# Graph layer: weighted one-hots made three steps earlier, the last group over its two filled tiles, the last node tiles in banks of their own

**Profiler page.** How to read it: one execution, slowest core, us unless ns; L and a number is a source line. 1 busy time by engine, 2 the same in 40 slices (tenths; PEclk the granted TensorE clock), 3 DMA queues, 4 the chain that set the end, 5 groups by cost and what they waited for, 6 DMA issues and landing times.

```text
span 1063.5 us, 22610 instructions
## 1 busy us (share of the span) xinstructions
PE 792.6 (75%) x5574; PEld 632.1 (59%) x5674; DVE 888.7 (84%) x2439; ACT 774.4 (73%) x3877; POOL 749.9 (71%) x811
## 2 busy tenths in 40 slices
PE   4557887877787777777777877777877777877774
PEld 4545776665565655655655655655665665665563
DVE  4656999888888888888888888888888888888885
ACT  2437997777777777777777777777777777777783
POOL 2177777777777777777777777777777777777750
PEclk9878999999999999999999999999999999999997
DMA  7675333333333333333333333333333333333210
GB/s 191 174 212 144 91 91 93 91 87 89 90 82 91 90 84 91 88 86 91 89 83 93 88 84 91 89 84 92 85 86 93 83 88 92 80 91 93 66 48 14
DMA packets 96810, 100.20 MB, mean 94 GB/s; under 512 B 43662, under 2 KB 71819, under 8 KB 96728
## 3 DMA queue, kind: packets, MB, share of 16 engines
q0 software_dynamic: 25120, 51.50, 19.1%
q1 hardware_dynamic: 65328, 44.90, 15.3%
q10 hardware_dynamic: 6328, 3.42, 1.2%
HBM read 88.12 MB, written 11.63 MB: 94 GB/s over the span
## 4 chain that ended last, share of the span: by engine, by line
POOL 65%; issue 22%; DVE 4%; SPq 3%; PE 3%; ACT 2%; DMA 1%; POOLq 0%; ACTq 0%; DVEq 0%
POOL a_src L544 65%; SPq L407 1%; DVE ps_h L379 1%; ACT junk L339 1%; SPq L417 1%; PE ps_h L774 1%; DMA dst_table<-tab_dst 1%; DVE tab_rest L963 1%; DVE tab_dst L969 0%; DVE cn L371 0%; PE ps_c L774 0%; DMA src_table<-tab_src 0%; DVE z L374 0%; DVE y L384 0%; PE ps_c L356 0%
## 5 line engine op out<-in xcount | busy, mean ns | idle before, releaser
L544 POOL DMA_INDIRECT a_src<-src_table,src_idx x782 | 742.9, 950 | 279.3 <-issue 279.0
L356 PE MATMUL ps_c<-a_src,ident 128*128 128x512 f32 x392 | 218.7, 640 | 180.1 <-DMA a_src<-src_table,src_idx 172.8
L339 ACT ACTIVATE junk<-ps_c 128x128 bf16<-128x128 f32 x784 | 206.1, 277 | 185.8 <-PE ps_c L848 185.6
L339 ACT ACTIVATE junk<-ps_h 128x128 bf16<-128x128 f32 x784 | 210.0, 306 | 22.2 <-ACT fin L689 17.4
L379 DVE SCALAR_TENSOR_TENSOR ps_h<-ps_h,rstd,beta_bc 128x128 f32<-128x128 f32 x784 | 220.6, 349 | 0.1
L366 PE MATMUL ps_h<-mid,z 128*128 128x128 f32 x1568 | 210.0, 278 | 7.8 <-DVE y L384 1.5
L366 PEld LDWEIGHTS ps_h<-mid,z 128*128 128x128 f32 x1568 | 210.1, 195 | 5.8
L867 PE MATMUL ps_o<-seg,y 128*128 128x64 f32 x1568 | 198.2, 270 | 4.6 <-DVE y L384 4.6
L867 PEld LDWEIGHTS ps_o<-seg,y 128*128 128x128 f32 x1568 | 192.5, 193 | 4.8 <-DVE y L384 4.8
L356 PEld LDWEIGHTS ps_c<-a_src,ident 128*128 128x128 f32 x392 | 59.2, 190 | 215.8 <-issue 177.2
L339 ACT ACTIVATION_READ_ACCUMULATOR junk<-ps_h 128x1 f32 x784 | 186.1, 238 | 0.0
(11 more groups left out here) (150 smaller groups left out, 623.1 us busy)
## 6 DMA issues: line engine op xcount, KB each, us to landing
dst_bc<-dst_dram SPq DMA_DIRECT2D x98, 252.0 KB
a_src<-src_table,src_idx POOLq DMA_INDIRECT x782
win<-dst_table SPq DMA_DIRECT2D x196, 31.5 KB
dst_table<-tab_dst SPq DMA_DIRECT2D x12, 384.0 KB, 2.9
src_table<-tab_src SPq DMA_DIRECT2D x12, 256.0 KB, 3.4
out<-fin ACTq DMA_DIRECT2D x23, 128.0 KB, 1.9
x_all<-in_x SPq DMA_DIRECT2D x3, 768.0 KB, 11.2
x_all<-in_x SPq DMA_DIRECT2D x1, 512.0 KB, 8.6
```

The lines of the kernel that those rows point to most:

```text
L339: ins = nc.scalar.activation(junk[:, which, junk_buf, t, :], bank[:, t, :], ACT.Square, accum_out=sums[:, t:t + 1])
L356: nc.tensor.matmul(bank[:], ident[:], a_src[:, slot, :, :], start=True, stop=True)
L544: nc.gpsimd.indirect_dma_start(out=dest, out_offset=None, in_=table, in_offset=bass.IndirectOffsetOnAxis(ap=index, axis=0)).then_inc(done, 16)
```

**Timings so far.**

| what | value |
|---|---|
| time, median of 3 runs | 1063.81 us (1062.59 to 1064.43) |
| the profiled execution | 1065.29 us, its span 1063.5 us |
| busy share of the span | VectorE 84%, TensorE 75%, ScalarE 73%, GpSimd 71% |
| first and last row fetch issued on GpSimd | 48.9 us, 1028.9 us |
| end of the last scale and shift of the second norm on VectorE | 1051.35 us |
| u_low on ScalarE, mean of one over 4 tiles | 611 ns |
| y on VectorE, mean of one over 4 tiles | 685 ns |
| sums of squares of the last group, ScalarE | 1048.49 to 1049.64 us |
| last three scalings, ScalarE | 0.88 us from 1058.60 us |
| issue of the last two stores, SyncE | 0.42 us from 1059.51 us, 0.31 us from 1059.98 us |

**Task.**

```python
def _L0_gnn_ref(x, edge_index, edge_attr, w1, b1, g1, be1, w2, b2, g2, be2):
    source, target = (edge_index[0], edge_index[1])
    ef = jnp.concatenate([x[source], x[target]], axis=1)
    h = jax.nn.leaky_relu(layer_norm(ef @ w1 + b1, g1, be1), SLOPE)
    h = jax.nn.leaky_relu(layer_norm(h @ w2 + b2, g2, be2), SLOPE)
    h = h * edge_attr[:, None]
    return jax.ops.segment_sum(h, target, num_segments=N)

edge_index = jnp.stack([src, dst])
x = _layernorm(x + _L0_gnn_ref(x, edge_index, edge_weight, ...), axis=-1)
```

**Patch.** The one-hot matrix and its product with the weights move from the step of lag 5 to the step of lag 2, so the weighted matrix is kept in 8 buffers in place of 4 until the sum at lag 6. The helpers take a number of tiles; with the last group it is 2, in every operation. The last three node tiles go to three PSUM banks, each product has its own signal, and the statistics of a tile wait for its product alone. VectorE scales the last of the three tiles, ScalarE the other two. The last tile's store is issued first, and the scaled tiles lie in a buffer of the table stage.

```diff
-        seg = sb("seg", [P, J, T, W], F32)
+        seg = sb("seg", [P, K, T, W], F32)
...
-        fin3 = sb("fin3", [P, NN - 2 * (R - 1), C], F32)
+        fin3 = tab_rest[:, 0, :, :]
...
-        ps_l = ps_t[0][:].rearrange("p (t c) -> p t c", t=T)
+        ps_l = ps_c + ps_h
...
-        onehot_ready = sems("onehot_ready")
+        onehot_ready = sem("onehot_ready")
+        seg_ready = sem("seg_ready")
...
+        def filled(r, k, lag):
+
+            return tiles(K * r + k - lag) if isinstance(r, int) else T
...
-        def act_sum_squares(which, junk_buf, bank, sums):
-            for t in range(T):
+        def act_sum_squares(which, junk_buf, bank, sums, m=T):
+            for t in range(m):
                 ins = nc.scalar.activation(junk[:, which, junk_buf, t, :], bank[:, t, :], ACT.Square,
                                            accum_out=sums[:, t:t + 1])
             return ins
...
-        def act_low2(bank):
-            return nc.scalar.activation(u_low[:], bank[:], ACT.Copy, scale=SLOPE)
-
-        def pe_source_rows(bank, slot):
-            nc.tensor.matmul(bank[:], ident[:], a_src[:, slot, :, :], start=True, stop=True)
-
-        def pe_turn(b):
-            for t in range(T):
+        def act_low2(bank, m=T):
+            return nc.scalar.activation(u_low[:, 0:m, :], bank[:, 0:m, :], ACT.Copy, scale=SLOPE)
+
+        def pe_source_rows(bank, slot, m=T):
+            nc.tensor.matmul(bank[:, 0:m, :], ident[:], a_src[:, slot, 0:m, :], start=True, stop=True)
+
+        def pe_turn(b, m=T):
+            for t in range(m):
                 mm = nc.tensor.transpose(ps_cT[:, t * P:(t + 1) * P], cn[:, b, t, :], ident[:])
             return mm
 
...
-        def pe_second_product(b, bank):
-            nc.tensor.matmul(bank[:], ones_bf[:], b2_rows[:], start=True, stop=True)
-            for t in range(T):
+        def pe_second_product(b, bank, m=T):
+            nc.tensor.matmul(bank[:, 0:m, :], ones_bf[:], b2_rows[:, 0:m, :], start=True, stop=True)
+            for t in range(m):
                 mm = nc.tensor.matmul(bank[:, t, :], z[:, b, t * P:(t + 1) * P], mid[:, W2, :],
                                       start=False, stop=True, skip_group_check=True)
             return mm
...
-        def dve_normalise(b, bank, rstds):
-            return nc.vector.tensor_tensor(cn[:, b, :, :], bank[:], rstds.unsqueeze(2).to_broadcast([P, T, C]), ALU.mult)
-
-        def dve_leaky1(b):
-            return nc.vector.scalar_tensor_tensor(z[:, b, :], ps_cT[:], g1_low[:, 0:1], aff[:, b, :],
+        def dve_normalise(b, bank, rstds, m=T):
+            return nc.vector.tensor_tensor(cn[:, b, 0:m, :], bank[:, 0:m, :],
+                                           rstds[:, 0:m].unsqueeze(2).to_broadcast([P, m, C]), ALU.mult)
+
+        def dve_leaky1(b, m=T):
+            return nc.vector.scalar_tensor_tensor(z[:, b, 0:m * P], ps_cT[:, 0:m * P], g1_low[:, 0:1], aff[:, b, 0:m * P],
                                                   op0=ALU.mult, op1=ALU.max)
 
-        def dve_scale_shift2(bank, rstds):
-            for t in range(T):
+        def dve_scale_shift2(bank, rstds, m=T):
+            for t in range(m):
                 ins = nc.vector.scalar_tensor_tensor(bank[:, t, :], bank[:, t, :], rstds[:, t:t + 1], beta2_bc[:],
                                                      op0=ALU.mult, op1=ALU.add)
             return ins
 
-        def dve_leaky2(slot, bank):
-            return nc.vector.tensor_tensor(y[:, slot, :, :], bank[:], u_low[:], ALU.max)
+        def dve_leaky2(slot, bank, m=T):
+            return nc.vector.tensor_tensor(y[:, slot, 0:m, :], bank[:, 0:m, :], u_low[:, 0:m, :], ALU.max)
 
         def dve_accumulate(part, sums):
...
-                full = NN - LATE if NL == P else NN - LATE - 1
+                late = NN - LATE
+                sp.wait_ge(rstdf_ready, R + 1)
+                sp.dma_start(out[(NN - 1) * P:N], fin3[0:NL, late - 1, :]).then_inc(out_done[0], 16)
                 sp.wait_ge(fin_ready, R)
-                sp.dma_start(out[LATE * P:(LATE + full) * P].rearrange("(t p) c -> p t c", p=P),
-                             fin3[:, 0:full, :]).then_inc(out_done[0], 16)
-                if NL < P:
-                    sp.dma_start(out[(NN - 1) * P:N], fin3[0:NL, full, :]).then_inc(out_done[0], 16)
-                sp.wait_ge(out_done[0], 16 * (1 + (NL < P)))
+                sp.dma_start(out[LATE * P:(NN - 1) * P].rearrange("(t p) c -> p t c", p=P),
+                             fin3[:, 0:late - 1, :]).then_inc(out_done[0], 16)
+                sp.wait_ge(out_done[0], 32)
...
-                        act_sum_squares(1, g5.buf, ps_h[g5.buf], ssq[:, b, 1, :]).then_inc(ssq2_ready[g5.place], 1)
+                        act_sum_squares(1, g5.buf, ps_h[g5.buf], ssq[:, b, 1, :],
+                                        filled(r, k, 5)).then_inc(ssq2_ready[g5.place], 1)
...
-                        act_high1(g3.buf).then_inc(aff_ready[g3.place], 1)
+                        act_high1(g3.buf, filled(r, k, 3)).then_inc(aff_ready[g3.place], 1)
...
-                        act_sum_squares(0, g.buf, ps_c[g.buf], ssq[:, 1 - b, 0, :]).then_inc(ssq1_ready[g.place], 1)
+                        act_sum_squares(0, g.buf, ps_c[g.buf], ssq[:, 1 - b, 0, :],
+                                        filled(r, k, 1)).then_inc(ssq1_ready[g.place], 1)
                     if norm2:
                         act.wait_ge(u_ready[g5.place], g5.count)
-                        act_low2(ps_h[g5.buf]).then_inc(low_ready[g5.place], 1)
+                        act_low2(ps_h[g5.buf], filled(r, k, 5)).then_inc(low_ready[g5.place], 1)
...
-                for j in range(late):
-                    ins = nc.scalar.activation(fin3[:, j, :], ps_l[:, j, :], ACT.Copy, scale=rstdf[:, 0, j:j + 1])
+                for j in range(late - 1):
+                    ins = nc.scalar.activation(fin3[:, j, :], ps_l[j][:, 0, :], ACT.Copy, scale=rstdf[:, 0, j:j + 1])
...
-                        pe_turn(g.buf).then_inc(cT_ready[g.place], 1)
+                        pe_turn(g.buf, filled(r, k, 3)).then_inc(cT_ready[g.place], 1)
                     if live(r, k, 1):
                         g = Back(counts, turns, k, 1)
                         if live(r, k, 3):
...
                             pe.wait_ge(cn_ready[g3.place], g3.count)
                         short = T - tiles(r * K + k - 1) if isinstance(r, int) else 0
                         pe.wait_ge(gathered[g.slot], g.turn * (16 * T) - 16 * short if short else g.turn * (16 * T))
-                        pe_source_rows(ps_c[g.buf], g.slot)
+                        pe_source_rows(ps_c[g.buf], g.slot, filled(r, k, 1))
                         pe.wait_ge(pick_ready[g.place], g.count)
                         pe.wait_ge(win_in[g.slot // 2], g.turn * 32)
-                        for t in range(T):
+                        for t in range(filled(r, k, 1)):
                             mm = nc.tensor.matmul(ps_c[g.buf][:, t, :], pick[:, g.buf, t * P:(t + 1) * P],
                                                   win[:, g.slot, :], start=False, stop=True, skip_group_check=True)
                         mm.then_inc(c_ready[g.place], 1)
...
                             g6 = Back(counts, turns, k, 6)
                             pe.wait_ge(y_ready[g6.place], g6.count)
                         pe.wait_ge(z_ready[g.place], g.count)
-                        pe_second_product(g.buf, ps_h[g.buf]).then_inc(h_ready[g.place], 1)
+                        pe_second_product(g.buf, ps_h[g.buf], filled(r, k, 4)).then_inc(h_ready[g.place], 1)
                     if live(r, k, 6):
 
                         g = Back(counts, turns, k, 6)
...
 
                             pe.wait_ge(acc_done, g.count)
                         at = HOP * g.place
-                        for t in range(T):
-                            mm = nc.tensor.matmul(ps_o[:, at:at + W], y[:, g.place, t, :], seg[:, g.place, t, :],
+                        for t in range(filled(r, k, 6)):
+                            mm = nc.tensor.matmul(ps_o[:, at:at + W], y[:, g.place, t, :], seg[:, g.slot, t, :],
                                                   start=(g.place == 0 and t == 0), stop=True, skip_group_check=True)
                         if g.place == J - 1:
                             mm.then_inc(o_ready, 1)
...
                 pe.wait_ge(fin_ready, R - 1)
                 for j in range(NN - LATE):
                     at = MARGIN + (LATE + j) * P
-                    mm = nc.tensor.matmul(ps_l[:, j, :], acc[:, at:at + P], less_mean[:], start=True, stop=True)
-                mm.then_inc(fT_ready, 1)
+                    nc.tensor.matmul(ps_l[j][:, 0, :], acc[:, at:at + P], less_mean[:], start=True,
+                                     stop=True).then_inc(fT_ready, 1)
 
             def general():
                 with pe.Fori(0, G // 2) as i:
...
                     g2_, g3, g5 = (Back(counts, turns, k, lag) for lag in (2, 3, 5))
```

(62 more changed lines are left out.)

**Predicted.** GpSimd's 782 row fetches were taken to set the pace from 49 to 1029 us, so only the tail could shorten: 0.85 + 0.55 + 0.57 + 0.3 + 0.33 + 0.98 + 0.46 + 0.4 = 4.4 us, giving 1059.4 us, range 1058.0 to 1061.3 us.

**After the run.** Change in run time: -0.19%.

The changed kernel took 1061.49 us (median of 16 runs, 1060.12 to 1063.15), beside 1063.34 us before (median of 16 runs): the ratio is 0.9981, with a 95% interval from 0.9973 to 0.9989. It is 1.9 us faster, where 4.4 us were forecast, and lies 0.2 us above the upper end of the stated range.

The account below looks back on a forecast made before the run.

Parts of the forecast that it names:

- The terms of the tail: Behind the last row fetch, some 34 us paced by VectorE and ScalarE: the gains there sum to 4.4 us.
- the two steps with the last one-hots: Tail, step from 1037.45 us and the next: last group's one-hot work halves, reciprocal starts earlier; about 0.85 us gained.
- scale and shift: Tail, last group: scale and shift halves with two tiles, 0.57 us gained.
- The halved squares: Tail, last group: the squares halve, 0.55 us gained.
- u_low and y together: Tail, last group: both operations halve, u_low gaining 0.3 us and y 0.33 us.
- the sum on TensorE: Tail, last group: the sum, which runs slowly after an idle stretch, halves; 0.98 us gained.
- the statistics behind the first product: Tail, last node tiles: statistics that begin behind the first product hide two of three, 0.46 us gained.
- VectorE's scaling and the order of the stores: End of the tail: VectorE's scaling and the earlier first store bring the second store forward by about 0.4 us.
- The rival named in the prediction: Loop: late row buffers stall GpSimd 0.02 us in each of 196 groups, adding 4 us; slower given 0.03.

**Why the prediction was wrong.**

**The main cause.** The change took 4.0 us off the work behind the last row fetch (the tail), close to the 4.4 us forecast, and lengthened the 1027 us ahead of it (the front) by some 2 us, so that 1.9 us were left. The tail fell from 34.59 to 30.63 us; the time fell only from 1063.34 to 1061.49 us, and on a second chip from 1065.09 to 1063.03 us.

**The step that failed.** The prediction said that from 49 to 1029 us GpSimd's 782 row fetches set the pace at 950 ns each, that the moved one-hots cost VectorE the same in each full step, and that the change is therefore worth nothing there. The first two hold: in the changed kernel no other engine made GpSimd wait, and the one-hot takes 423 ns after and 432 ns before. The conclusion does not, because the length of a fetch itself depends on when VectorE does what: GpSimd's row fetches collide with VectorE's comparison pick, an operation of 0.35 us that runs once per group. A fetch that starts while pick is running takes up to 138 ns longer. The mean of 950 ns hid this: in the kernel before the median is 945 ns, and behind the first 20 fetches 24 took 970 ns or more (here called long), all of them beside a pick. With the one-hots moved, pick starts at other moments of the fetch cycle: 97 to 110 fetches of a profile start inside a pick, where with the one-hots at their old place 73 to 78 do; 26 to 34 are long, where 22 to 27 were; and the long ones in the third group of a round of eight rose from 0, 3 and 1 in three profiles to 6, 8 and 8 in three others.

**What shows it.** That the front grew is shown by the times. With the one-hots moved alone the kernel took 1065.53 us against 1065.09 us, although its tail was 0.8 us shorter; with all but the one-hots changed it took 1062.55 us, and the 2.5 us gained are nearly the 2.8 us by which its tail was shorter. Each of these ratios is uncertain by about 1 us, so the split is only rough. That pick lengthens the fetches is shown by a run with pick in another form, one that takes 0.7 us and writes a sum out as well. There 0 and 1 long fetches are left in the two kernels, and all 215 fetches that start inside a pick take 940 to 947 ns. The last fetch starts at 1025.5 us in the kernel before and at 1025.3 us in the changed one. The changed kernel took 1058.56 us with that pick, ratio 0.9955, although its pick is twice as long; by the medians its front fell by 3.5 us, from 1029.0 to 1025.5 us (an estimate, over two chips, from the medians less the tail of a profile).

The Trainium skill, "SBUF — State Buffer", section "Who interferes with whom", says that GpSimd shares one pair of SBUF ports with VectorE, that a tensor_scalar can take this pair in its two-port modes when its operands meet certain conditions, and that the form that also writes out its accumulator does not. The traces fit this, though they show no ports: pick is a tensor_scalar, its fetches are the long ones, and the form with the sum leaves them at 0.94 us. The same section says that whoever issues first holds the pair for the whole instruction. That fits as well: from 100 ns behind pick's start on, the later a fetch starts, the less it loses, 108 ns in the mean at 100 to 120 ns and 34 ns at 180 to 200 ns, as if all were released at the same moment of the pick.

**What stays open.** How much of the longer front the collisions make is not settled. Summed over a trace, the long fetches differ by 0.7 us (2.0 us in the mean of three profiles without the move, 2.8 us with it), while the medians ask for 2.1 us on the first chip and 1.7 us on the second (0.6 to 2.6 us by the interval of its ratio). The ordinary fetch also varies from one execution to the next, with medians from 944 to 947 ns, and one ns is 0.8 us on 782 fetches. It has a part in the runs with the slow pick too: of the 3.8 us by which the fetches behind the first 20 are shorter in the changed kernel's trace with the slow pick, 2.0 us are those of the long ones and 1.8 us those of ordinary ones, which took 943.6 in place of 946.0 ns in the mean; but 943.6 to 943.8 ns were also seen in two traces with the fast pick. Whether unprofiled executions of the changed kernel have more collisions than the profiled ones, or a slower ordinary fetch, is open.

**The terms of the tail.** They held, 4.4 us forecast and 3.96 us measured. From the two steps with the last one-hots 0.85 us were forecast, and the scale and shift that follows them starts 0.87 us earlier (13.33 us behind the last fetch before, 12.46 us after). The halved squares gave 0.52 us (forecast 0.55), scale and shift 0.52 (0.57), u_low and y together 0.47 (0.63), the sum on TensorE 0.86 (0.98; its eight matmuls took 1.97 us at a granted clock of 0.50, the 1.2 GHz level, after 3.4 us of idle time; the eight of the step before took 1.10 us at 1.00), the statistics behind the first product 0.39 (0.46). VectorE's scaling and the order of the stores brought the second store 0.70 us forward, where 0.4 were forecast, but 0.37 us were given back, since the larger store now comes last. That term was 0.33 us in the end. One reading was off without touching the sum: of the 279 us that the prediction calls issue time between the fetches, 41 us lie ahead of the first one, so that 238 us, 0.30 us for each, stand between them.

**The rival named in the prediction** was that longer steps free the row buffers too late and stall GpSimd. That did not happen: in the changed kernel the buffer of the first group was free 8.5 us before GpSimd needed it again, and 18 us or more from the fifth group on. That the time ahead of the last fetch could grow was right, but by luck: the mechanism was another. The range, up to 1061.3 us, allowed for nothing of the kind.

**What to carry to other kernels.**

A sequence that is bound by one engine's issue rate is not out of reach of the others: before calling a stretch unaffected, look at the spread of the bounding instruction's own length, and at what runs beside the long ones. Moving work of equal cost on another engine can change how often the two collide. Here the stretch called unaffected grew by about 2 us, half of a gain of 4.0 us that was otherwise forecast well; the collisions seen in the traces make up 0.7 us of it. And compare a profiled execution's time with the median before stretches of two profiles are set side by side: one of the two executions here was 2 us off.

**What the runs showed that was not expected.**

- VectorE's comparison pick in the form that also writes a sum took 718 ns in the mean and 80 ns more to read the sum out, in place of 349 ns, and yet made the changed kernel 2.6 parts in a thousand faster (ratio 0.9955 against 0.9981, two chips): the stretch up to the last fetch fell by 3.5 us by the medians, and the tail grew by 0.65 us.
- The same edit made the kernel before 24.8 us slower. Its steps have less room: where the pipeline catches up with the fetches at the start, the scale and shift of successive steps lie 4.00 us apart before and 3.88 us after the change. With the slow pick they lie 4.41 and 4.28 us apart. In the kernel before, the scale and shift of a group then falls ever further behind the group's last fetch, from 31 us in the 43rd group to 47 us in the 183rd, while in the changed kernel it goes from 28 to 25 us. So the moved one-hots do shorten the loop's step, which is worth nothing as long as the fetches set the pace and pick is short. These are the rows of VectorE's timeline with the fast pick, first of the kernel before and then of the changed one:

```profile
98.31 1.12 DVE L379 SCALAR_TENSOR_TENSOR ps_h<-ps_h,rstd,beta_bc 128x128 f32<-128x128 f32 x4
...
102.32 1.12 DVE L379 SCALAR_TENSOR_TENSOR ps_h<-ps_h,rstd,beta_bc 128x128 f32<-128x128 f32 x4
...
106.32 1.13 DVE L379 SCALAR_TENSOR_TENSOR ps_h<-ps_h,rstd,beta_bc 128x128 f32<-128x128 f32 x4
```

```profile
100.10 1.12 DVE L385 SCALAR_TENSOR_TENSOR ps_h<-ps_h,rstd,beta_bc 128x128 f32<-128x128 f32 x4
...
103.98 1.12 DVE L385 SCALAR_TENSOR_TENSOR ps_h<-ps_h,rstd,beta_bc 128x128 f32<-128x128 f32 x4
...
107.86 1.12 DVE L385 SCALAR_TENSOR_TENSOR ps_h<-ps_h,rstd,beta_bc 128x128 f32<-128x128 f32 x4
```
